# Five VectorE score steps of 16 on transposed offsets, in place of two on PSUM and four transposed, in a graph attention kernel

## The diff under test

The two steps on PSUM masks go; five steps of 16, evenly spaced, are VectorE's, all from transposed offsets. ScalarE does the score of the other eleven. The scaled masks and their transposes are 128x2560 in place of 128x2048 (`sc`, `mt`). The small per-block work of VectorE and ScalarE is moved to other slots, and so are two DMAs of the end.

```diff
@@ -54,15 +54,12 @@
 
 
 
-
     QRING = 6
-    D_OF_16 = (0, 3)
-    T_OF_16 = (5, 8, 11, 13)
-    V_OF_16 = D_OF_16 + T_OF_16
+    T_OF_16 = (3, 6, 9, 12, 15)
     TC = len(T_OF_16)
     MC = (SQ - TC) * P
     BANKS, LEAD, AHEAD = 5, 3, 4
-    SQUARES_AT, TANH_AT, SCALED_AT = 9, 45, 54
+    SQUARES_AT, TANH_AT, SCALED_AT = 9, 46, 56
     CONSTANTS = (0.5, 1.5)
     C_HALF, C_3HALF = range(2)
     ROOT_MAGIC = 0x5F3759DF
@@ -206,14 +202,8 @@
 
             return (2 * b + pair) % 3 * 512
 
-        def is_d(g):
-            return g % 16 in D_OF_16
-
         def is_t(g):
             return g % 16 in T_OF_16
-
-        def is_v(g):
-            return g % 16 in V_OF_16
 
         def tile_of(g):
 
@@ -230,17 +220,13 @@
 
             return g // 16 * len(steps) + sum(k < g % 16 for k in steps)
 
-        def d_upto(g):
-
-            return upto(g, D_OF_16)
-
         def v_upto(g):
 
-            return upto(g, V_OF_16)
+            return upto(g, T_OF_16)
 
         def v_at(n):
 
-            return n // len(V_OF_16) * 16 + V_OF_16[n % len(V_OF_16)]
+            return n // len(T_OF_16) * 16 + T_OF_16[n % len(T_OF_16)]
 
         def a_upto(g):
 
@@ -320,10 +306,10 @@
                 transpose(b * NQ + 3)
                 if b + 1 < NB:
                     transpose(b * NQ + 4)
-                else:
-                    sp.dma_start(xb[:, :, :], rows(x, b)).then_inc(xb_in, 16)
                 if b > 0:
                     store(b - 1)
+                if b + 1 == NB:
+                    sp.dma_start(xb[:, :, :], rows(x, b)).then_inc(xb_in, 16)
             for pair in range(2):
                 sp.wait_ge(last_ok, pair + 1)
                 rows_of = slice((NB - 1) * BLK + 2 * pair * P, (NB - 1) * BLK + (2 * pair + 2) * P)
@@ -362,7 +348,6 @@
                     return
                 b, k = q // NQ, q % NQ
                 if q >= QRING:
-                    pool.wait_ge(masked, d_upto((q - QRING + 1) * SQ))
                     pool.wait_ge(summed, a_upto((q - QRING + 1) * SQ))
 
                     pool.wait_ge(mt_in[(q - QRING + 1) % 2], 16 * ((q - QRING + 1) // 2 + 1))
@@ -425,8 +410,6 @@
                 act.wait_ge(a8_in[b % 2], b // 2 * 16 + 16)
                 if m_upto(g) < BANKS:
                     act.wait_ge(bits_ok, 1)
-                elif is_d(bank_before(g)):
-                    act.wait_ge(t_ok, v_upto(bank_before(g) + 1))
                 else:
                     act.wait_ge(exp_ok, bank_before(g) + 1)
                 nc.scalar.activation(bank(g)[:, :], a8row[:, b % 2 * BLK:b % 2 * BLK + BLK], ACT.Relu,
@@ -434,7 +417,7 @@
 
             def exp_step(g):
                 j = col_of(g)
-                if is_v(g):
+                if is_t(g):
                     act.wait_ge(t_ok, v_upto(g + 1))
                     source, offset = t_sb[:, v_upto(g) % 3, :], bias[:, j:j + 1]
                 else:
@@ -471,7 +454,7 @@
                     if b > 0 and SCALED_AT <= j < SCALED_AT + R:
                         scaled_sum(b, j - SCALED_AT)
                     exp_step(g)
-                    if g + AHEAD < NB * ST and not is_v(g + AHEAD):
+                    if g + AHEAD < NB * ST and not is_t(g + AHEAD):
                         score(g + AHEAD)
 
 
@@ -517,7 +500,7 @@
             for t in range(VD, NT):
                 nc.scalar.activation(vd(t), vd(t), ACT.Copy, scale=st[:, 13, t:t + 1]).then_inc(v_act, 1)
             for g in range(AHEAD):
-                if not is_v(g):
+                if not is_t(g):
                     score(g)
             for b in range(NB):
                 act_block(b)
@@ -693,7 +676,6 @@
                 if stage == 3:
 
                     if b > 1:
-                        dve.wait_ge(masked, d_upto((b - 1) * ST))
                         dve.wait_ge(summed, a_upto((b - 1) * ST))
                     after(links[0])
                     for r in range(R):
@@ -706,14 +688,10 @@
                 scores, t = a8row[:, b % 2 * BLK:b % 2 * BLK + BLK], t_sb[:, n % 3, :]
                 if n >= 3:
                     dve.wait_ge(exp_ok, v_at(n - 3) + 1)
-                if is_d(g):
-                    dve.wait_ge(masked, d_upto(g) + 1)
-                    offsets = bank(g)[:, :]
-                else:
-                    q, c = g // SQ, T_OF_16.index(g % 16)
-                    dve.wait_ge(mt_in[q % 2], 16 * (q // 2 + 1))
-                    offsets = mt[:, q % 2, :, :].rearrange("p (r c) k -> p r c k", c=TC)[:, :, c, :]
-                    scores, t = scores.rearrange("p (r k) -> p r k", k=P), t.rearrange("p (r k) -> p r k", k=P)
+                q, c = g // SQ, T_OF_16.index(g % 16)
+                dve.wait_ge(mt_in[q % 2], 16 * (q // 2 + 1))
+                offsets = mt[:, q % 2, :, :].rearrange("p (r c) k -> p r c k", c=TC)[:, :, c, :]
+                scores, t = scores.rearrange("p (r k) -> p r k", k=P), t.rearrange("p (r k) -> p r k", k=P)
                 V.scalar_tensor_tensor(t, scores, nb8[:, j:j + 1], offsets, ALU.max, ALU.add).then_inc(t_ok, 1)
 
             x2, y = fs[:, 2, :], fs[:, 4, :]
@@ -770,16 +748,16 @@
 
             def finish(b, k, slot):
 
-                if (k, slot) == (0, 1):
+                if (k, slot) == (0, 0):
                     fin_sums(b, 0)
                     fin_sums(b, 1)
-                if (k, slot) == (0, 2):
+                if (k, slot) == (0, 1):
                     fin_den(b)
-                if (k, slot) in ((1, 0), (1, 1)):
-                    fin_squares(b, slot)
-                if (k, slot) in ((1, 2), (1, 3)):
-                    fin_seed(b, slot - 2)
-                if (k, slot) == (2, 4):
+                if (k, slot) in ((0, 4), (1, 0)):
+                    fin_squares(b, k)
+                if (k, slot) in ((1, 1), (1, 2)):
+                    fin_seed(b, slot - 1)
+                if (k, slot) == (2, 3):
                     fin_norm(b)
                 if (k, slot) in ((3, 0), (3, 1)):
                     fin_gain(b, slot)
@@ -790,14 +768,10 @@
                 dve.wait_ge(a8_in[b % 2], b // 2 * 16 + 16)
                 for k in range(NQ):
                     item = (b + 1) * (NQ * R) + R * k
-                    for slot in range(len(V_OF_16)):
-                        step(b * ST + k * SQ + V_OF_16[slot])
+                    for slot in range(len(T_OF_16)):
+                        step(b * ST + k * SQ + T_OF_16[slot])
                         if b > 0:
                             finish(b, k, slot)
-                        if (b, k, slot) == (0, 0, 0):
-                            dve.wait_ge(mu_ok, 1)
-                            V.tensor_copy(musum[:, :], mu_ps).then_inc(mu_out, 1)
-                            scale(0)
                         if slot == 0:
                             if (b, k) != (0, 0):
                                 next_max(item + 1)
@@ -807,14 +781,13 @@
                             make_mask(item + 2)
                             if b == 0 and k < 2:
                                 next_max(NQ * R + k)
+                            next_max(item + 2)
                         if slot == 2:
-                            next_max(item + 2)
-                        if slot == 3:
                             next_max(item + 3)
-                        if slot == 4 and k < NQ - 1:
+                        if slot == 3 and k < NQ - 1:
                             scale(b * NQ + k + 1)
                             make_mask(item + 4)
-                        if slot == 4 and k == NQ - 1:
+                        if slot == 3 and k == NQ - 1:
                             if b + 1 < NB:
                                 row_stats(b + 1, 0)
                                 row_stats(b + 1, 1)
@@ -823,7 +796,7 @@
                                 row_stats(b + 1, 2)
                                 row_stats(b + 1, 3)
                             scale(b * NQ + k + 1)
-                        if slot == 5:
+                        if slot == 4:
                             next_max(item + 4)
 
             for k in range(NQ):
@@ -837,6 +810,9 @@
             dve.wait_ge(consts, 1)
             for stage in range(4):
                 row_stats(0, stage)
+            scale(0)
+            dve.wait_ge(mu_ok, 1)
+            V.tensor_copy(musum[:, :], mu_ps).then_inc(mu_out, 1)
             for b in range(NB):
                 dve_block(b)
 
@@ -934,17 +910,12 @@
                     pe.wait_ge(diag_ok, b + 1)
                 if g % SQ == 0:
                     wait_mask(pe, R * q + R - 1)
-                if not is_d(g):
-                    pe.wait_ge(score_ok, a_upto(g + 1))
-                elif m_upto(g) >= BANKS and is_d(bank_before(g)):
-                    pe.wait_ge(t_ok, v_upto(bank_before(g) + 1))
-                elif m_upto(g) >= BANKS:
-                    pe.wait_ge(exp_ok, bank_before(g) + 1)
+                pe.wait_ge(score_ok, a_upto(g + 1))
                 for r in range(R):
```

(5 more changed lines are left out.)

## The computation

```python
def reference(x, adj, L0_gnn_a):                 # x 8192x128 f32, adj 8192x8192 int32
    h = jnp.maximum(_layernorm(x, axis=-1), 0.0)
    return x + _L0_gnn_ref(h, adj, L0_gnn_a)

def _L0_gnn_ref(x, adj, a):
    ...
    D = a.shape[0] // 2
    x_tan = _logmap0(x)
    wh1 = x_tan @ a[:D]
    wh2 = x_tan @ a[D:]
    e = jax.nn.leaky_relu(wh1 + wh2.T, ALPHA)    # 8192 x 8192, ALPHA = 0.2
    scores = jnp.where(adj > 0, e, NEG_INF)
    attention = jax.nn.softmax(scores, axis=1)
    x_tan_prime = attention @ x_tan
    return _proj(_expmap0(x_tan_prime))
```

## The kernel as it stood

| | before |
|---|---|
| time, median of 3 | 1251.63 us (1248.5 to 1253.15) |
| the profiled execution: time, span | 1249.04 us, 1247.2 us |
| busy over the span: TensorE, VectorE, ScalarE | 1194.6, 1132.0, 1136.8 us (96, 91, 91%) |
| chain that ended last: TensorE products (L959), mask matmuls (L944), ScalarE in all | 56%, 11%, 8% |
| mean of one: VectorE score addition (L717) | 744 ns, from `mt` as from PSUM |
| mean of one: row maximum (L644), clip (L546), scaling (L654) | 2280, 1220, 347 ns |
| mean of one: exponential from PSUM, from SBUF (L445); Relu (L432) | 676, 719, 679 ns |
| DMA share, 500 to 600 us | 0.88 |
| one transpose (`mt<-sc`), issue to landing | 4.7 us |

### Profiler output for the unedited kernel

How to read it: one execution, slowest core, us unless ns; L and a number is a source line. 1 busy time by engine, 2 the same in 40 slices (tenths; PEclk the granted TensorE clock), 3 DMA queues, 4 the chain that set the end, 5 groups by cost and what they waited for, 6 DMA issues and landing times.

```text
span 1247.2 us, 30657 instructions
## 1 busy us (share of the span) xinstructions
PE 1194.6 (96%) x11669; PEld 1172.8 (94%) x11669; DVE 1132.0 (91%) x1868; ACT 1136.8 (91%) x2012; POOL 301.3 (24%) x495
## 2 busy tenths in 40 slices
PE   7777999999999999999999999999999999999996
PEld 6667999999999999999999999999999999999996
DVE  8799999999999899999999899999999999999533
ACT  5896899999999899999999989999999999999995
POOL 3100013214141322314241422314231320413010
PEclk9987999999999999999999999999999999999998
DMA  9962879788979889898979889888989878896321
GB/s 231 186 141 52 152 153 168 142 167 156 181 137 173 156 152 174 152 174 156 164 140 181 162 144 165 156 175 150 166 158 169 162 143 172 153 170 127 52 44 26
DMA packets 198034, 186.55 MB, mean 150 GB/s; under 512 B 138432, under 2 KB 163072, under 8 KB 197888
## 3 DMA queue, kind: packets, MB, share of 16 engines
q0 software_dynamic: 44784, 138.17, 58.8%
q1 hardware_dynamic: 153104, 46.44, 21.1%
HBM read 281.02 MB, written 4.23 MB: 229 GB/s over the span
## 4 chain that ended last, share of the span: by engine, by line
PE 67%; issue 8%; ACT 8%; POOL 7%; DVE 5%; DMA 3%; SPq 0%; ACTq 0%; DVEq 0%; POOLq 0%
PE acc L959 56%; PE mb L944 11%; ACT mb L432 3%; ACT p_sb L445 2%; POOL s_sb L370 2%; POOL fs L381 2%; DMA s_sb<-in_adj_dram 1%; POOL fs L379 1%; POOL fs L382 1%; DMA mt<-sc 1%; DVE junk L644 1%; ACT ob L457 1%; POOL fs L380 1%; DVE sc L654 1%; DVE s_sb L546 1%
## 5 line engine op out<-in xcount | busy, mean ns | idle before, releaser
L959 PE MATMUL acc<-v,p_sb 128*128 128x129 f32 x8192 | 1027.4, 279 | 0.0
L959 PEld LDWEIGHTS acc<-v,p_sb 128*128 128x128 f32 x8192 | 956.5, 192 | 0.0
L644 DVE CUSTOM_DVE_ANT_0 junk<-s_sb,brow 128x2048 bf16<-128x2048 bf16 x248 | 565.5, 2280 | 0.0
L445 ACT ACTIVATE p_sb<-mb,pbias 128x512 f32<-128x512 f32 x640 | 430.1, 676 | 16.1 <-PE acc L959 11.8
L432 ACT ACTIVATE mb<-a8row,rbias 128x512 f32<-128x512 f32 x640 | 434.5, 679 | 0.0
L445 ACT ACTIVATE p_sb<-t_sb,bias 128x512 f32<-128x512 f32 x384 | 276.1, 719 | 63.0 <-DVE t_sb L717 41.5
L370 POOL DMA_DIRECT2D s_sb<-in_adj_dram x256 | 147.6, 600 | 673.0 <-PE mb L944 321.5
L944 PE MATMUL mb<-diag,s_sb 128*128 128x128 bf16 x3072 | 263.6, 220 | 19.2 <-DVE diag L701 9.1
L944 PEld LDWEIGHTS mb<-diag,s_sb 128*128 128x128 bf16 x3072 | 212.1, 98 | 36.8 <-ACT mb L432 19.6
L717 DVE SCALAR_TENSOR_TENSOR t_sb<-a8row,nb,mt 128x512 f32<-128x512 f32 x256 | 190.0, 744 | 1.2 <-ACT p_sb L445 1.2
L717 DVE SCALAR_TENSOR_TENSOR t_sb<-a8row,nb,mb 128x512 f32<-128x512 f32 x128 | 95.2, 744 | 61.1 <-PE mb L944 60.2
(11 more groups left out here) (121 smaller groups left out, 346.8 us busy)
## 6 DMA issues: line engine op xcount, KB each, us to landing
s_sb<-in_adj_dram POOLq DMA_DIRECT2D x256, 512.0 KB, 8.8
v<-in_x_dram SPq DMA_DIRECT2D x8, 512.0 KB, 7.2
a8row<-a_rows_dram SPq DMA_DIRECT2D x16, 256.0 KB, 3.8
ob<-in_x_dram POOLq DMA_DIRECT2D x15, 256.0 KB, 5.3
out_dram<-ob SPq DMA_DIRECT2D x15, 256.0 KB, 2.5
mt<-sc SPq DMA_TRANSPOSE x64, 4.7
xb<-in_x_dram SPq DMA_DIRECT2D x1, 256.0 KB, 3.7
out_dram<-ob SPq DMA_DIRECT2D x2, 128.0 KB, 1.8
```

The source lines that it names most:

```text
L445: nc.scalar.activation(p_sb[:, g % 4, :], source, ACT.Exp, bias=offset).then_inc(exp_ok, 1)
L644: V.tensor_tensor_reduce(product, mask_at(item // R, r), brow[:, k * QW:(k + 1) * QW], 1.0, -1.0, ALU.mult, ALU.max, pm[:, r, k:k + 1]).th ...
L959: last = T.matmul(acc[:, c:c + DV], p_sb[:, g % 4, r * P:(r + 1) * P], v[:, col_of(g), :], start=(j == 0 and r % 2 == 0), stop=True, skip_ ...
```

## On the chip

Change in run time: +5.0%.

The changed kernel took 1312.47 us (median of 3 runs, 1308.48 to 1315.63), against 1251.63 us before: ratio 1.0503, 95% interval 1.0484 to 1.0521. The forecast was 1240 us.

A forecast was written before the change was run, and what follows sets the result against it. The prediction took TensorE to bound the steady part; 1251.6 us, less 18 for mask steps it no longer does, plus 6 for gain lost to ScalarE's waits, gave about 1240 us, range 1229 to 1256.

The forecast's parts named there:

- it gains slack: VectorE drops one 0.744 us addition in 16 steps, pays some 0.15 us for wider scaling, and so gains slack.
- I expect no wait from it: Transposes a quarter wider raise the DMA share from 0.88 to about 0.93, without causing a wait.
- a whole ring: On the DMA side, a whole ring of quarters was said to be ahead, so no wait was expected.
- The gain on TensorE: One mask step fewer in 16 on TensorE, 0.24 to 0.34 us each, 64 times: 15 to 22 us.
- the prediction's sum: 1251.6 - 18 + 6, about 1240 us, with 18 us taken off for TensorE's mask steps.
- A third to a half of the gain is lost: ScalarE, going from 94% to nearly 99% busy, cannot keep pace without waits, which costs that part of TensorE's gain.
- The strongest other side: ScalarE, 0.56 us more work a quarter, becomes the bound with 5% waits: about 1275 us; slower by over 0.5% had 0.16.
- milder: The same ScalarE-bound case with 3% of waits instead of 5%, ending at 1253 us; no chance of its own given.
- 36 were forecast: ScalarE's added work: one more Relu per 16 steps, one exponential read from PSUM; some 0.56 us a quarter.
- four scalings cost 0.15 us more: VectorE's wider scaling was to cost some 0.15 us more per 16 steps.
- The DMA share of 0.93: Transposes a quarter wider were to put the DMA share from 0.88 to about 0.93.
- VectorE's waits for PSUM masks ended: VectorE's waits for masks, 6.8 us in 400 us, were to end with the change.

## Afterwards

### Why the prediction was wrong

**The main cause.** The change took out the two VectorE additions of every 16 steps that needed no transpose. They, with the row maximum between them, made up much of what VectorE did while the next quarter's transpose was under way: 8.6 us passed between scaling and first use at the end of a block of rows, where the transpose needed 4.7. Afterwards VectorE had 4.1 us of its own work (2.9 us at the end of a block) between scaling a quarter's masks and the first addition that reads their transpose, which lands 4.9 us after its issue. It stood idle 111.7 us in all for transposes, where before it never did, and as it had been 96% busy in the steady part it became the engine that sets the time. With this wait alone taken away (the additions read a constant tile, all transposes still made), the changed kernel took 1247.5 us instead of 1312.5. In the other direction, the kernel before, with only an early read of the transpose (1252.0 us by itself) and a late scaling, took 1364.8 us.

**The sum on VectorE closes.** From before to after its busy time fell by 27.1 us (1132.0 to 1104.9) and its idle time rose by 93.7 (115.2 to 208.9, span less busy time): 66.6 us, the difference of the two spans. The idle time splits by its waits: 111.7 us new for transposes, 24.9 more for free score buffers (26.1 for 1.2), 9.4 more for GpSimd (29.2 for 19.8), 8.7 more for small results of ScalarE, and 60.2 us of waits for PSUM masks gone, +94.5 in all. VectorE's waits over the whole span (in all, times, longest), before:

```profile
DVE t_sb L717 <- PE mb L944: 60.2, 44, 8.3
DVE fs L757 <- POOL fs L383: 19.8, 14, 2.6
...
DVE t_sb L717 <- ACT p_sb L445: 1.2, 1, 1.2
```

and after:

```profile
DVE t_sb L695 <- DMA mt<-sc: 111.7, 59, 5.3
DVE fs L735 <- POOL fs L368: 29.2, 14, 2.3
DVE t_sb L695 <- ACT p_sb L428: 26.1, 14, 3.3
```

**The step that failed: "it gains slack" and "I expect no wait from it".** The prediction said so of VectorE, because it lost an addition a quarter, and of the DMA transposes, because they raised the DMA engines' busy share only to 0.93. Both are totals. A round trip that VectorE starts and then waits for itself is in neither: it depends on what stands between the two ends in VectorE's program. The prediction looked at how far ahead the loads were, a whole ring, and not at how far ahead the transposes were. In place of slack and no wait, the runs show 111.7 us of waits for transposes, and a DMA share of 0.83 (500 to 600 us) with them.

**The place in TensorE's order does not count, VectorE's own work does.** With VectorE's first step of every 16 two places later (steps 5, 8, 10, 12, 14) the changed kernel took 1306.4 us: VectorE's own order was unchanged, its waits for transposes fell from 111.7 to 62.6 us, and those for free score buffers rose from 26.1 to 74.3. With the scaling put earlier in three quarters of four it took 1293.5 us; the transposes then took 7.9 instead of 4.9 us. With the transpose read two steps earlier in the kernel before, but 6.8 us of VectorE's work still ahead of it, it took 1252.0 us.

**The gain on TensorE was over-sized, and all of it was lost.** The prediction gave a mask step 0.24 to 0.34 us. TensorE's timeline of the kernel before, where two mask steps stand with two products (16 instructions):

```profile
559.93 0.61 PE L944 MATMUL mb<-diag,s_sb 128*128 128x128 bf16 x8
...
562.22 0.61 PE L944 MATMUL mb<-diag,s_sb 128*128 128x128 bf16 x8
```

The same of the changed kernel with VectorE's additions on the constant tile, where one mask step stands with two products:

```profile
561.52 0.39 PE L917 MATMUL mb<-diag,s_sb 128*128 128x128 bf16 x4
...
563.59 0.39 PE L917 MATMUL mb<-diag,s_sb 128*128 128x128 bf16 x4
```

The pairs are 2.29 and 2.07 us long: a mask step costs 0.22 us, 64 of them 14 us (by TensorE's busy time over the span 15.0), where the prediction's sum took 18. "A third to a half of the gain is lost" was too little also: even without any wait for transposes the change stood at a ratio of 0.9998. TensorE was then idle for 12.5 us in 500 where it had been for 3.6; 6.4 of 9.4 us in front of mask steps, in 400 us, were for a score of ScalarE's. How much of this is ScalarE's load and how much the order of the steps was not isolated; the load alone, one more Relu in every 16 steps of the kernel before, cost 3 us.

**The strongest other side named the wrong engine.** The prediction's way to a slower kernel had ScalarE as the bound, at 1275 us or, milder, 1253. ScalarE fell from 94 to 91% busy in the steady part; it waited for VectorE (93.7 us over the span, 41.5 before).

**What held.** ScalarE's busy time rose by 29 us (36 were forecast), four scalings cost 0.15 us more, and the median transpose, a quarter wider, landed only 0.2 us later. The DMA share of 0.93 that was forecast came with the wait taken away (0.93 in 500 to 600 us, 0.94 in 500 to 1000), and brought none of the loss. VectorE's waits for PSUM masks ended, as forecast (6.4 us of the 6.8 in 400 us that the prediction gave were such waits). The page "DMA: Bandwidth & Descriptors" of the Trainium skill, section "Anatomy of one DMA — SWDGE (gpsimd) path", splits the time of a DMA on another path into a fixed part and one by size. The transposes of these traces likewise show a part that does not go with the bytes: from 128x2048 to 128x2560, a quarter more, the median went from 4.7 to 4.9 us and the shortest from 4.2 to 4.8, 4% and 14% longer.

The page "Perfetto Trace Analysis" of the Trainium skill, section "Identifying the Most-Contended Engine", takes the engine of highest occupancy for the one to work on, and would have TensorE's headroom judged by its weight loads among others. By that rule it would be TensorE or ScalarE here (TensorE 91%, its weight loads 88%, ScalarE 89%), and not VectorE (84%). The measurement decides otherwise: the edit that took VectorE's wait away gave 65 us.

### What to carry to other kernels

For every buffer that an engine sends off and reads back later (a DMA transpose here), add up the work that stands between the two in that engine's own program, and compare it with the issue-to-landing time: here 6.8 us (5.7 at a block's end) against 4.7 left the time within 0.3%, 4.1 and 2.9 against 4.9 cost 5%. When a change takes "unneeded" work from such an engine, ask whether that work was what covered a round trip. An engine that is 84% busy can set the time if its idle time is waits for what it began itself; read its own waits, not its share.

### What the runs showed of the hardware

The transposes do not land in a fixed time. Started earlier in three quarters of four, with every instruction the same, the median went from 4.9 to 7.9 us, and with VectorE's wait gone, at a DMA share of 0.94 instead of 0.84 (500 to 1000 us), to 6.9 us. In the kernel before made late, at a share of 0.77 instead of 0.88, the transposes of 128x2048 took 4.3 us instead of 4.7. That they met the loads of `adj` where they took longer is likely, but no run took the loads away.

How long GpSimd's additions and products of 128x4 take depends on what VectorE does beside them. They take 0.20 us when VectorE is idle. Beside a clip, a row maximum or an addition whose inputs are all in SBUF they mostly last until about that instruction's end. Beside an addition that reads its offsets from PSUM they take 0.20 us again: in the kernel before, one at 565.25 us beside such an addition took 0.20 us, and one at 567.01 beside an addition on transposed offsets 0.59. Timeline of the kernel after (start us, us, engine, line):

```profile
600.08 2.29 DVE L627 CUSTOM_DVE_ANT_0 junk<-s_sb,brow 128x2048 bf16<-128x2048 bf16 x1
600.18 2.25 POOL L366 TENSOR_TENSOR fs<-con,fs 128x4 f32<-128x4 f32 x1
...
606.33 0.20 POOL L367 TENSOR_TENSOR fs<-fs 128x4 f32<-128x4 f32 x1
...
607.96 0.17 DVE L735 TENSOR_SCALAR fs<-fs 128x4 f32<-128x4 f32 x1 [2.05 <-POOL fs L368]
```

The page "SBUF — State Buffer" of the Trainium skill, section "SBUF: two separate sides", describes an exclusive lock on a port pair that GpSimd shares with VectorE; these lines agree. VectorE then waited 2.05 us for the end of that chain. Such waits are 29.2 us over the span in the changed kernel and 19.8 in the one before, so they are 9.4 us of the difference. They are not its cause: in the changed kernel with the constant tile they are 42.5 us, and the loss is gone.
